# VectorE's column copies written as a maximum over one element, in a two-layer graph network

### What does this kernel compute?

```python
def gcn_conv(x, edge_index, W, b, num_nodes):      # twice, relu behind each
    ...                                            # self loops added, norm = dinv[src] * dinv[dst]
    h = x @ W
    msg = h[src] * norm[:, None]
    return jax.ops.segment_sum(msg, dst, num_segments=num_nodes) + b

def _L1_gnn_ref(x, edge_index, W1, b1, W2, b2):
    ...
    edge_features = jnp.concatenate([x[src], x[dst]], axis=-1)
    h = jax.nn.relu(edge_features @ W1 + b1)
    edge_out = h @ W2 + b2
    agg = jax.ops.segment_sum(edge_out, dst, num_segments=n)
    ...
    return agg / jnp.clip(counts, 1.0)[:, None]

h = jnp.maximum(_layernorm(x, axis=-1), 0.0)
x = x + _L0_gnn_ref(h, ...)
h = jnp.maximum(_layernorm(x, axis=-1), 0.0)
x = x + _L1_gnn_ref(h, ...)
```

### What does the change do?

VectorE's 48 column copies in each group become reductions: input and output get an inner axis of one element, and the maximum is taken over it. Bytes, addresses, order, semaphores and ScalarE's columns stay.

```diff
-                columns = column_steps(dve, dve.tensor_copy, p, 0, BY_DVE, cols_by_dve)
+                columns = column_steps(dve, lambda out, col: dve.tensor_reduce(
+                    out.unsqueeze(2), col.unsqueeze(2), AX_X, ALU.max), p, 0, BY_DVE, cols_by_dve)
```

### Where does the old version spend its time?

How to read it: one execution, slowest core, us unless ns; L and a number is a source line. 1 busy time by engine, 2 the same in 40 slices (tenths; PEclk the granted TensorE clock), 3 DMA queues, 4 the chain that set the end, 5 groups by cost and what they waited for, 6 DMA issues and landing times.

```text
span 5780.6 us, 123237 instructions
## 1 busy us (share of the span) xinstructions
PE 2952.1 (51%) x15876; PEld 2675.9 (46%) x15877; DVE 3089.4 (53%) x21888; ACT 3010.0 (52%) x26092; POOL 4267.3 (74%) x4416
## 2 busy tenths in 40 slices
PE   4444444444444445444444444495655555555555
PEld 3344333333433344444444444475555555555555
DVE  5566666666666466666666666643333333333333
ACT  3877777777777687777777777621111111111111
POOL 2677777777777677777777777667777777777776
PEclk9855656565566656666656656577777777777777
DMA  2211111111111111111111111143333333333322
GB/s 49 46 28 30 30 29 29 29 30 30 30 29 29 28 28 32 31 31 32 31 31 32 32 31 31 28 126 85 85 85 86 86 85 85 86 86 86 85 86 77
DMA packets 288092, 295.72 MB, mean 51 GB/s; under 512 B 141524, under 2 KB 192866, under 8 KB 286838
## 3 DMA queue, kind: packets, MB, share of 16 engines
q0 software_dynamic: 137568, 192.36, 13.6%
q1 hardware_dynamic: 148492, 95.76, 5.9%
q10 hardware_dynamic: 1168, 0.30, 0.0%
HBM read 263.21 MB, written 24.87 MB: 50 GB/s over the span
## 4 chain that ended last, share of the span: by engine, by line
POOL 50%; issue 25%; SPq 20%; PE 2%; DVE 1%; ACT 1%; DVEq 0%; POOLq 0%; DMA 0%; ACTq 0%
POOL gath L555 50%; SPq L461 15%; SPq L342 4%; SPq L443 1%; PE ps_a L1254 1%; ACT hidden L1060 0%; DVEq L379 0%; PE ps_a L1189 0%; DVE onehot L634 0%; DVE hi_hot L683 0%; PE ps_z L1227 0%; ACT acc L1054 0%; PE ps_z L1189 0%; SPq L484 0%; POOLq L561 0%
## 5 line engine op out<-in xcount | busy, mean ns | idle before, releaser
L555 POOL DMA_INDIRECT gath<-conv_table,idx x2736 | 2722.2, 995 | 880.3 <-issue 829.5
L1060 ACT ACTIVATE hidden<-acc 64x4 uint8 x24960 | 2469.4, 187 | 390.0 <-issue 385.9
L1254 PE MATMUL ps_a<-onehot,gath 128*64 128x128 f32 x5472 | 1250.9, 421 | 1862.8 <-DMA b_win<-conv_table 1151.0
L1254 PEld LDWEIGHTS ps_a<-onehot,gath 128*64 128x64 f32 x5472 | 1109.3, 226 | 1925.9 <-issue 1469.2
L358 DVE COPY hidden<-acc 64x4 uint8 x18720 | 1571.8, 198 | 697.1 <-issue 679.9
L555 POOL DMA_INDIRECT gath<-source_table,idx x1563 | 1515.2, 969 | 508.4 <-issue 475.7
L1153 ACT ACTIVATE hidden<-hidden 128x1024 f32<-128x1024 f32 x196 | 206.6, 1054 | 1690.5 <-DVE hidden L930 1690.5
L1366 PE MATMUL ps_e<-b_win,onehot_t 128*128 128x128 f32 x3126 | 661.2, 397 | 795.8 <-DVE onehot_t L918 795.8
L1366 PEld LDWEIGHTS ps_e<-b_win,onehot_t 128*128 128x128 f32 x3126 | 611.5, 300 | 832.9 <-issue 455.8
L930 DVE TENSOR_TENSOR hidden<-ps_e,gath 128x1024 f32<-128x1024 f32 x196 | 239.4, 1221 | 1261.0 <-DMA gath<-source_table,idx 1241.9
L762 DVE TENSOR_TENSOR onehot<-ps_a,rel_col 128x1024 f32<-128x1024 f32 x588 | 715.6, 1217 | 103.7 <-issue 95.0
(11 more groups left out here) (131 smaller groups left out, 1192.2 us busy)
## 6 DMA issues: line engine op xcount, KB each, us to landing
b_win<-conv_table SPq DMA_DIRECT2D x6240, 0.2 KB
rel_bc<-relative_targets_bf SPq DMA_DIRECT2D x196, 256.0 KB
gath<-conv_table,idx POOLq DMA_INDIRECT x2736, 2.4
gath<-source_table,idx POOLq DMA_INDIRECT x1563, 2.5
b_win<-target_table SPq DMA_DIRECT2D x196, 64.0 KB
source_table<-onehot_t SPq DMA_DIRECT2D x25, 256.0 KB, 2.3
target_table<-hidden SPq DMA_DIRECT2D x25, 256.0 KB, 2.5
conv_table<-t_sb SPq DMA_DIRECT2D x5, 640.0 KB, 7.7
```

The lines of the kernel that those rows point to most:

```text
L555: pool.indirect_dma_start(out=gath[:, s, c, 0:width], out_offset=None, in_=table, in_offset=bass.IndirectOffsetOnAxis(ap=idx[:, s, c:c + 1 ...
L1060: columns = column_steps(act, lambda out, col: act.activation(out, col, ACT.Copy), p, BY_DVE, BY_COLS, cols_by_act)
L1254: last = pe.matmul(ps_a[0:lhs.shape[1], k, 0:W], lhs, onehot[:, k, c, :], start=(c == 0), stop=(c == n - 1))
```

### How fast was the old version?

| what | value |
|---|---|
| median of 3 runs | 5782.6 us (5777.73 to 5793.36) |
| profiled execution | 5782.32 us, span 5780.6 us |
| POOL (GpSimd) busy | 4267.3 us, 74% |
| DVE (VectorE) busy | 3089.4 us, 53% |
| ACT (ScalarE) busy | 3010.0 us, 52% |
| PE (TensorE) busy | 2952.1 us, 51% |
| chain that ended last | POOL 50%, issue 25%, SP's queue 20% |

### What did the forecast say?

The prediction took GpSimd's gather stream, about 3603 us, to bound the convolution passes. Undisturbed gathers would save about 150 us, 60% of it, some 90 us, reaching the end: 5695 us, range 5630 to 5800 us.

### Faster or slower?

Change in run time: -0.23%.

| | before | after |
|---|---|---|
| median, 11 runs each | 5779.11 us (5772.2 to 5793.36) | 5767.68 us (5762.7 to 5770.21) |
| ratio, 95% interval | | 0.9977 (0.9969 to 0.9985) |
| span of the profiled execution | 5780.6 us | 5767.8 us |
| POOL busy | 4267.3 us | 4130.4 us |
| DVE busy | 3089.4 us | 2877.5 us |

What follows compares the result with a forecast made beforehand.

Steps and rivals of the forecast that it cites:

- the 90 us forecast: Whole kernel: some 90 us off, 60% of the gain from gathers no longer held up, with the edge pass unchanged.
- Copies hold up GpSimd's gathers, reductions don't: Convolution passes: gathers fall from 995 ns to an undisturbed 0.94 us; 2736 x 0.055 us = about 150 us would go.
- Gathers hold up the copies in turn: VectorE's copies beside gathers: 32 take 2.91 us where 16 alone take 1.32 us, read as mutual hold-up.
- Reductions as short as copies: VectorE: a four-element reduction no longer than a copy's 198 ns, at the same spacing, about 83 ns.
- The strongest way to a slower kernel: VectorE: reductions 198 ns apart without overlap, 48 taking 9.5 us, not 4.0; about 6500 us. Chance of slower by over 0.3%: 0.19.
- GpSimd's stream bounds the convolution passes: Convolution passes: 2736 gathers at 1.32 us each, about 3603 us, with hardly any wait for another engine.
- The path of the columns can't go much under 8.1 us a group: Column path: ScalarE waits 1.07 us a group for transposed columns, of a 9.2 us period, so floor about 8.1 us.
- the 60% of the gain: Convolution passes: share of the about 150 us counted on to reach the end, some 90 us.
- GpSimd's waits for free slots: Convolution passes: the column path's lumps at the chunk work will make GpSimd wait, so not all the gain reaches the end.

### Why was the prediction wrong?

The measured time, 5767.7 us, lies inside the range of 5630 to 5800 us, and the kernel is faster, but by 11 us (ratio 0.9977, 0.9969 to 0.9985) and not by the 90 us forecast. The range reached past the time of the kernel before, so a time inside it says nothing for the mechanism. The main cause: SyncE's queue, which fetches 16 rows of every group by single DMAs, needs about 9.05 us a group, as much as GpSimd's gathers needed before. The change shortened the gathers and left the queue as it was. With 8 rows a group moved from the queue to VectorE, the same change from copies to reductions is worth 120.5 us (5766.66 to 5646.17 us); with 16 rows on the queue it is worth 11 us.

- **Copies hold up GpSimd's gathers, reductions don't: right.** The mean gather went from 995 to 944 ns, 140 us of busy time in all, where about 150 us had been estimated. With reductions in the first pass alone, gathers took 944 ns in the first pass and 987 ns in the second of one execution. The Trainium skill, on the page "SBUF — State Buffer", section "Who interferes with whom", says that on trn2 `tensor_reduce` never contends with GpSimd for their shared ports while `copy` can in its two-port modes; the trace agrees in that the longest gather took 1128 ns beside reductions and 1497 ns beside copies. That the ports are the reason, no run here shows.
- **Gathers hold up the copies in turn: not shown by the rows it was read from.** The prediction took 32 copies in 2.91 us, where 16 took 1.32 us, for a sign of it. They are two batches of 16 in one row. The next two batches, listed apart, take 2.92 us from start to end as well (1.33, a pause of 0.28, 1.31 us), beside gathers of 0.94 to 1.00 us. Single copies did reach 427 ns, with a median of 179 ns, and no reduction took over 197 ns; what held those copies up is open.
- **Reductions as short as copies: right, with room.** A reduction over an axis of one, four bytes on each of 64 partitions, takes 167 ns, a copy took 198 ns; 16 of them take 1.16 us instead of 1.32 us. The strongest way to a slower kernel, reductions that don't overlap, did not come about. The page "VectorE: DVE Perf Modes" of the Trainium skill, section "Rules for kernel authors", calls `tensor_reduce` the slowest operation of VectorE; at four bytes a partition the trace has it the faster of the two.
- **GpSimd's stream bounds the convolution passes: the step that failed.** It was inferred from an engine that hardly ever waits. That shows that GpSimd was saturated, not that it was the only one. The queue of SyncE was saturated too: it waited for 54.1 us in the 3.3 ms from 400 to 3700 us before, and issued eight groups in 72.52 us before and in 72.35 us after. The profile of the kernel before had it at 20% of the chain that ended last: in the second pass its rows led that chain with 49.1%, in the first GpSimd's gathers with 74.6%. TensorE waited 1112.4 us for the queue's rows beside 550.7 us for gathers.
- **The path of the columns can't go much under 8.1 us a group: mis-sized.** That floor was read from ScalarE's waits, 1.07 us of 9.2 us. Beside VectorE's and ScalarE's columns the path has a third member, the queue with its 16 rows, at 9.05 us, and it was left out. So the 60% of the gain that were to reach the end came down to 11 us. The 60% had no working behind it: of what was to hold back the rest, GpSimd's waits for free slots, no row gave a size. With 8 rows moved off the queue, gathers that took 114 us less in all made the kernel 120.5 us faster, so next to nothing was lost on the way (104.4 us between the spans of the two profiled executions).
- **Where the 11 us came from.** In the profiled executions GpSimd ended the first pass 17 us after the queue's last row before, and 47 us ahead of it after. The last stores of the second pass's table start 26.0 us behind the rows before and 11.8 us after. With reductions in the first pass alone the kernel took 5769.44 us, in the second alone 5778.28 us, where the kernel before took 5778.41 us beside them. This place of the small gain is supported, not beyond doubt: half of it in each pass would be a ratio of 0.999, just outside the interval with reductions in the second pass (0.9993 to 1.0011) and inside the one with reductions in the first (0.9977 to 0.9995).

### What carries over to other kernels?

An engine that never waits is saturated, but another may be as well: before a gain on one stream is counted, work out the time per group of every stream that feeds the same consumer, DMA queues with their own issue time included, and take the longest of what is left. Read the waits of the consumer for it, stretch by stretch: here TensorE waited 462 us for gathers in the second half of the first pass (1000 to 1890 us) and 812 us for SyncE's rows in the second pass (1960 to 3740 us), so no single stream was the bound of both. In a kernel tuned until its streams balance, one edit can look worthless that is worth ten times as much beside a second one: 11 us alone, 120.5 us with 8 rows off the queue.

### What did the runs show of the hardware that was not expected?

- Fetching single rows at addresses from registers kept SyncE's queue busy here: 16 rows take 6.52 us. Each row starts 0.42 us after the one before, of which the DMA instruction is 0.225 us and two register instructions are 0.075 us; the rest are short gaps in which the profile shows no wait.
- The copies' interference is uneven: the median gather took 944 ns in the kernel before too, and the mean of 994 ns (400 to 3700 us) comes from a part of them, up to 1497 ns.
- VectorE's batches came no sooner for shorter columns. The two batches of 16 shown below start 1.61 us apart with copies and 1.62 us with reductions. What the shorter instructions save comes back as idle time before the next batch, 0.47 us instead of 0.28 us. VectorE's sequencer loads the next 16 addresses in 1.10 us in both kernels; that this load sets the pace is likely, not shown. The two batches, before, then after (start, us, what, idle before):

```profile
2412.58 1.33 DVE L358 COPY hidden<-acc 64x4 uint8 x16 [1.15 <-issue]
2414.19 1.31 DVE L358 COPY hidden<-acc 64x4 uint8 x16 [0.28 <-issue]
```

```profile
2407.05 1.15 DVE L814 TENSOR_REDUCE hidden<-acc 64x4 uint8 x16 [1.16 <-issue]
2408.67 1.16 DVE L814 TENSOR_REDUCE hidden<-acc 64x4 uint8 x16 [0.47 <-issue]
```
